# Attention's output, the third norm and the routing, split by batch and moved beside other work

## What was changed

The phases for output, third norm and routing between attention and the last experts are gone. A class holds the same steps by block or by batch. The first batch's steps are called from the loops of attention's last two heads, one per half key tile; the second batch's from the experts' loop, between chunks, while the experts work on the first batch. The token weights of the experts now sit in a ring of 8 chunks (13 before), and SyncE stores and loads them per batch. `M` and `SIDE` are the banks of PSUM used.

```diff
-            o, den, inv = attention_phase(... o_loaded, inverted, x, stats, woT, block_rows, oT, done)
-            output_phase(nc, ps, x, stats, woT, block_rows, sum_rows, sums_stored, o, den, inv,
-                         o_loaded, inverted, oT, done)
-        norm_phase(nc, sem, "n3", ps, x, stats, xnT, ident, gateT, logits)
-        comb_stored = sem("r3_comb_stored")
-        routing_phase(nc, sem, "r3", ps, logits, rank, ident, combT, comb_rows[1], comb_stored)
-        expert_phase(nc, sem, "e3", ps, x, xnT, wgate, wup, wdown, comb_rows[1], comb_stored, ident,
-                     out_dram=out_dram)
+            late = Late(sem, kept, ps, x, stats, xnT, ident, gateT, logits, rank, combT, comb_rows[1], woT,
+                        block_rows, sum_rows, o, den, inv, o_loaded)
+            attention_phase(nc, sem, kept, ps, v, identb, q_head, k_head, vals, q_rows, k_rows, qk_loaded,
+                            qk_stored, sum_rows, sums_stored, late)
+            expert_phase(nc, sem, "e3", ps, x, xnT, wgate, wup, wdown, comb_rows[1], late.comb_stored, ident,
+                         out_dram=out_dram, beside=late, sums_stored=sums_stored)
...
 # expert_phase, TensorE, after up(c) and down(c - 2) (ScalarE and VectorE have the like)
+                    if beside is not None:
+                        beside.beside_pe(pe, blk * CH + c, SIDE)
...
 # expert_phase, SyncE
-            sp.wait_ge(comb_stored, 16 * (NB // 2))
-            for c in range(CH):
-                load(0, c)
+            if beside is None:
+                sp.wait_ge(comb_stored, 16 * (NB // 2))
+            else:
+                sp.wait_ge(sums_stored, 16 * SUM_DMAS * BH + PRIME)
+                beside.load_sums(sp, 1)
+                sp.wait_ge(comb_stored, 16)
+            for n in range(NB * CH):
+                if n >= CW:
+                    sp.wait_ge(weighted, n - CW + 1)
+                if beside is not None and n == BPS * CH:
+                    beside.store_comb(sp, 1)
+                    sp.wait_ge(comb_stored, 16 * 2)
+                load(n)
+                if out_dram is not None and n >= 2 * CH - 1 and n % CH == CH - 1:
+                    store(n // CH - 1)
...
 # attention_phase: at = tail(h, g, half) counts half key tiles from tile 10 of head 30
+    TAIL_FROM = (BH - 2) * KT + LAG + 1
+        return 2 * (h * KT + g - TAIL_FROM) + half
...
+    def tail_pe(self, pe, at, M):
+        if at in (4, 5, 7, 9):
+            blk = (4, 5, 7, 9).index(at)
+            self.spread_out(pe, blk, M + blk % 2, 2)
+        if at in (6, 8, 10, 12):
+            blk = (6, 8, 10, 12).index(at)
+            self.project(pe, blk, M + 2 + blk % 2, 2)
+        if 19 <= at < 19 + BPS:
+            self.turn(pe, at - 19, M + at - 19, BPS)
+        if 22 <= at < 22 + BPS:
+            self.score(pe, at - 22, M + at - 22)
+        if 24 <= at < 24 + BPS:
+            self.turn_back(pe, at - 24, M + at - 24)
+        if 41 <= at < 41 + BPS:
+            self.turn_comb(pe, at - 41, M + at - 41, BPS)
+
+    def tail_act(self, act, at, M):
+        if at == 16:
+            self.root(act, 0)
+        if 20 <= at < 20 + BPS:
+            self.keep_high(act, at - 20, M + at - 20)
+        if 23 <= at < 23 + BPS:
+            self.keep_scores(act, at - 23, M + at - 23)
+        if 25 <= at < 25 + BPS:
+            self.keep_logits(act, at - 25, M + at - 25)
+        if at == 29:
+            self.exps_shared(act, 0)
+            self.exps(act, 0)
...
+    def beside_pe(self, pe, n, S):
+        for i in range(BPS):
+            blk = BPS + i
+            if n == 6 + 2 * i:
+                self.spread_out(pe, blk, S, 1)
+            if n == 8 + 2 * i:
+                self.project(pe, blk, S + 1, 1)
+            if n == 20 + 3 * i:
+                self.turn(pe, blk, S + i % 2, 2)
+            if n == 23 + 3 * i:
+                self.score(pe, blk, S + i % 2)
+            if n == 25 + 3 * i:
+                self.turn_back(pe, blk, S + i % 2)
+            if n == 43 + i:
+                self.turn_comb(pe, blk, S + i % 2, 2)
+
+    def beside_act(self, act, n, S):
+        if n == 17:
+            self.root(act, 1)
...
+        if n == 37:
+            self.exps_shared(act, 1)
+            self.exps(act, 1)
+
+    def beside_dve(self, dve, n, S):
+        if n == 3:
+            self.invert(dve, 1)
+        for i in range(BPS):
+            blk = BPS + i
+            if n == 6 + 2 * i:
+                self.divide(dve, blk, S)
+            if n == 8 + 2 * i:
+                self.add(dve, blk, S + 1)
+            if n == 18 + 3 * i:
+                self.normalize(dve, blk)
+            if n == 21 + 3 * i:
+                self.keep_low(dve, blk, S + i % 2)
+            if n == 43 + i:
+                self.keep_comb(dve, blk, S + i % 2)
+        if n == 15:
+            self.vary(dve, 1)
+        if n == 17:
+            self.invert_root(dve, 1)
+        if 36 <= n < 42:
+            self.route(dve, 1, n - 36)
```

More of the change, by code:

```diff
@@ L563, in expert_phase @@
     rows = [P] * (CH - 1) + [TAIL]
-    cw_loaded = [sem(f"{tag}_cw_loaded{c}") for c in range(CH)]
+    CW = 8
+    cw_loaded = [sem(f"{tag}_cw_loaded{c}") for c in range(CW)]
     pieces = []
@@ L568, in expert_phase, with cw_count @@
         pieces.append([(a, b, (c * P + a) // I) for a, b in zip(cuts, cuts[1:])])
+    def cw_count(n):
+        return 16 * sum(len(pieces[m % CH]) for m in range(n % CW, n + 1, CW))
     with ExitStack() as tmp:
@@ L715, in _, with load, store @@
         def _(sp):
[L716 removed]
+            def load(n):
+                blk, c = divmod(n, CH)
                 for a, b, expert in pieces[c]:
[L719 to L723, removed]
[L724 to L737 removed]
+                    row = comb_rows[expert:expert + 1, blk * BLK:(blk + 1) * BLK]
+                    sp.dma_start(cw[a:b, n % CW, :], row.broadcast_to([b - a, BLK])).then_inc(cw_loaded[n % CW], 16)
+            def store(blk):
+                sp.wait_ge(added, blk + 1 + PRIME)
+                sp.dma_start(out_dram[:, blk * TPB:(blk + 1) * TPB, :],
+                             x[:, blk * TPB:(blk + 1) * TPB, :]).then_inc(stored, 16)
+            if beside is None:
[13 more added lines that the diff above has]
+                    store(n // CH - 1)
+            if out_dram is not None:
+                store(NB - 1)
             if out_dram is not None:
@@ L1244, in turn @@
                     weigh(h, i, g - 1, 1, last)
[L1245 to L1250, removed]
+                    late.tail_pe(pe, tail(h, g, 1), M)
             def pe_next(h, nxt, c, i):
@@ L1304, in _ @@
                 turn(h, h % BUFS, last=(h == BH - 1))
[L1305 to L1313, removed]
+            dve.wait_ge(values_placed, BH)
+            late.tail_dve(dve, M)
 def rows_of(blk):
@@ L1319, in rows_of @@
     return slice(b * ROWS_OF_BATCH, (b + 1) * ROWS_OF_BATCH)
[L1322 to L1339, removed]
@@ L1342, in output_divide @@
[L1342 to L1357, removed]
@@ L1360, in output_phase @@
[L1360 to L1379, removed]
-                if blk > BPS:
-                    output_add(dve, blk - 1, ps, 0, x, stats, done)
-        @block.tensor
-        def _(pe):
-            for blk in range(BPS, NB + 1):
-                if blk < NB:
-                    output_spread(pe, blk, ps, 0, block_rows, inv, inverted, done)
-                if blk > BPS:
-                    output_project(pe, blk - 1, ps, 0, oT, woT, done)
@@ new lines, with __init__, tiles, load_sums @@
+class Late:
+    def __init__(self, sem, kept, ps, x, stats, xnT, ident, gateT, logits, rank, combT, comb_rows, woT,
+                 block_rows, sum_rows, o, den, inv, o_loaded):
+        self.ps, self.x, self.stats, self.xnT, self.ident = ps, x, stats, xnT, ident
+        self.gateT, self.logits, self.rank, self.combT, self.comb_rows = gateT, logits, rank, combT, comb_rows
+        self.woT, self.block_rows, self.sum_rows = woT, block_rows, sum_rows
+        self.o, self.den, self.inv, self.o_loaded = o, den, inv, o_loaded
+        self.inverted = sem("lt_inverted")
+        self.spread = sem("lt_spread")
+        self.divided = sem("lt_divided")
+        self.projected = sem("lt_projected")
+        self.added = sem("lt_added")
+        self.step = sem("lt_step")
+        self.rooted = sem("lt_rooted")
+        self.normed = sem("lt_normed")
+        self.turned = sem("lt_turned")
+        self.high = sem("lt_high")
+        self.low = sem("lt_low")
+        self.scored = sem("lt_scored")
+        self.scored_kept = sem("lt_scored_kept")
+        self.back = sem("lt_back")
+        self.logits_kept = sem("lt_logits_kept")
+        self.chained = sem("lt_chained")
+        self.shifted = sem("lt_shifted")
+        self.exped = sem("lt_exped")
+        self.split = sem("lt_split")
+        self.comb_turned = sem("lt_comb_turned")
+        self.comb_kept = sem("lt_comb_kept")
+        self.comb_stored = sem("lt_comb_stored")
+        NH = NT // BATCH
```

(215 more changed lines are left out.)

37 lines of the change are left out of this document (20 added, 17 removed).

## The computation

```python
def _L0_ffn_ref(hidden_states, ...):
    x = hidden_states.reshape(-1, h)
    logits = jnp.einsum('th,eh->te', x, gate_w)
    probs = jax.nn.softmax(logits.astype(jnp.float32), axis=-1)
    topk_w, topk_i = jax.lax.top_k(probs, K)
    topk_w = topk_w / jnp.sum(topk_w, axis=-1, keepdims=True)
    combine = jnp.sum(jax.nn.one_hot(topk_i, E, dtype=topk_w.dtype) * topk_w[..., None], axis=1)
    g = jnp.einsum('th,ehi->eti', x, w_gate)
    u = jnp.einsum('th,ehi->eti', x, w_up)
    eo = jnp.einsum('eti,eih->eth', jax.nn.silu(g) * u, w_down)
    out = jnp.einsum('te,eth->th', combine, eo)
    sg = jax.nn.sigmoid(jnp.einsum('th,oh->to', x, shared_gate_w))
    so = jax.nn.silu(x @ sw_gate) * (x @ sw_up) @ sw_down
    return (out + sg * so).reshape(b, s, h)
...
    scores = jnp.einsum('bqhd,bkhd->bhqk', q, k)
    attn = jax.nn.softmax(scores.astype(jnp.float32), axis=-1)
    out = jnp.einsum('bhqk,bkhd->bqhd', attn, v).reshape(b, s, HIDDEN)
    return out @ wo.T
...
    x = x + 0.5 * _L0_ffn_ref(_layernorm(x, axis=-1), ...)
    x = x + _L0_attn_ref(_layernorm(x, axis=-1), ...)
    x = x + 0.5 * _L0_ffn_ref(_layernorm(x, axis=-1), ...)
```

## The kernel as it stood

| | |
|---|---|
| median of 3 runs | 1961.12 us |
| profiled execution, its own time | 1963.15 us |
| span of its trace | 1961.4 us |
| TensorE matmuls busy | 1818.1 us (93%) |
| VectorE busy | 1477.8 us (75%) |
| ScalarE busy | 1335.2 us (68%) |
| GpSimd busy | 336.1 us (17%) |
| expert products on VectorE, both mixtures | 208 of 689 ns |
| exponentials on ScalarE | 2048 of 595 ns |

### Its profile

The page is one execution under the profiler, slowest core; times in us unless marked ns, Lnnn a source line. Parts: engine busy times, 40 slices in busy tenths (PEclk is TensorE's granted clock), DMA queues, the critical chain, the costliest instruction groups (busy, mean ns, idle before and its releaser), DMA issues. The chain is left out here.

```text
span 1961.4 us, 36652 instructions
## 1 busy us (share of the span) xinstructions
PE 1818.1 (93%) x14715; PEld 716.9 (37%) x14715; DVE 1477.8 (75%) x1691; ACT 1335.2 (68%) x2497; POOL 336.1 (17%) x408
## 2 busy tenths in 40 slices
PE   5699997859999999999999999999999996599998
PEld 3466664711222222222222222222222222466665
DVE  6333335679999999999999999999999933623333
ACT  2222223614999999999999999999999993322222
POOL 3255551210000000000000000000000000055554
PEclk9899997856999999999999999999999997699999
DMA  4553320220010010010010010010000000085763
GB/s 113 101 131 113 112 80 1 82 95 1 20 32 24 20 34 22 20 36 20 20 37 19 21 36 19 23 34 19 25 32 20 21 27 26 4 157 120 129 112 58
DMA packets 66339, 98.75 MB, mean 50 GB/s; under 512 B 12013, under 2 KB 33330, under 8 KB 66170
## 3 DMA queue, kind: packets, MB, share of 16 engines
q1 hardware_dynamic: 62010, 94.32, 19.4%
q10 hardware_dynamic: 4160, 2.10, 0.4%
HBM read 84.94 MB, written 11.04 MB: 49 GB/s over the span
## 5 line engine op out<-in xcount | busy, mean ns | idle before, releaser
L1280 DVE TENSOR_REDUCE at_mx<-ps 128x1 f32<-128x1024 f32 x1024 | 1165.9, 1214 | 9.6 <-PE ps L1188 7.6
L1145 ACT ACTIVATE at_prob<-ps 128x512 f32<-128x512 f32 x2048 | 1097.7, 595 | 67.3 <-PE ps L1206 22.5
L1216 PE MATMUL ps<-at_prob,vals 128*32 128x256 f32 x8192 | 655.0, 391 | 13.4 <-ACT at_sums L1150 13.4
L1188 PE MATMUL ps<-k_head,q_head 48*128 48x512 bf16 x2048 | 638.9, 392 | 21.6 <-PEq L779 14.7
L1206 PE MATMUL ps<-q_head,k_head 51*128 51x512 bf16 x1924 | 582.8, 382 | 0.3 <-ACT at_prob L1145 0.3
L688 DVE TENSOR_TENSOR e_hidden<-e_part,ps 128x512 f32<-128x512 f32 (+1 forms) x208 | 143.3, 689 | 324.8 <-POOL e_part L665 319.2
L639 ACT ACTIVATE e_silu<-ps 128x512 f32<-128x512 f32 (+1 forms) x208 | 124.4, 598 | 324.9 <-PE ps L597 324.8
L665 POOL TENSOR_TENSOR e_part<-e_silu,e_cw 128x512 f32<-128x512 f32 (+1 forms) x208 | 264.5, 1272 | 371.9 <-ACT e_silu L639 202.3
L1216 PEld LDWEIGHTS ps<-at_prob,vals 128*32 128x32 f32 x8192 | 162.2, 108 | 427.4 <-ACT at_prob L1145 412.7
L1206 PEld LDWEIGHTS ps<-q_head,k_head 51*128 51x128 bf16 x1924 | 117.6, 93 | 403.7 <-ACT at_prob L1145 388.1
L605 PE MATMUL ps<-e_hidden,wdown 128*128 128x512 f32 (+1 forms) x416 | 214.9, 599 | 2.0 <-DVE e_hidden L688 2.0
(11 more groups left out here) (171 smaller groups left out, 926.8 us busy)
## 6 DMA issues: line engine op xcount, KB each, us to landing
e_cw<-comb_rows SPq DMA_DIRECT2D x80, 256.0 KB, 4.2
e_cw<-comb_rows SPq DMA_DIRECT2D x32, 224.0 KB, 6.1
e_cw<-comb_rows SPq DMA_DIRECT2D x32, 192.0 KB, 5.1
q_head<-q_rows SPq DMA_DIRECT2D x64, 96.0 KB
k_head<-k_rows SPq DMA_DIRECT2D x64, 96.0 KB
e_cw<-comb_rows SPq DMA_DIRECT2D x32, 160.0 KB, 4.4
e_cw<-comb_rows SPq DMA_DIRECT2D x48, 96.0 KB, 3.8
e_cw<-comb_rows SPq DMA_DIRECT2D x32, 128.0 KB, 6.2
```

The costliest lines, as they stand in the source:

```text
L1145: act.activation(prob[:, g % PROBS, c, :], ps[:, S + bank(i, g, c, last), :], ACT.Exp).then_inc(exped, 1)
L1188: one = pe.matmul(ps[:, at, :], q[i][HALF:HALF + KR, (j // CHUNKS) * P:(j // CHUNKS + 1) * P], k[i][HALF:HALF + KR, c * BLK:(c + 1) * BLK] ...
L1216: done_one = pe.matmul(ps[32 * j:32 * j + 32, O, half * HALF_BLK:(half + 1) * HALF_BLK], vals[i][:, g, :], prob[:, g % PROBS, 2 * half + j ...
L1280: dve.tensor_reduce(mx[i][:, j // 2, j % 2:j % 2 + 1], ps[:, at:at + 2, :].rearrange("p a t -> p (a t)"), AX.X, ALU.max).then_inc(max_redu ...
```

## Expected

The prediction took the kernel as serial between attention's last sums and a full expert stream, with TensorE setting the experts' pace. It summed -80.8 + 13 + 20 + 21 = -27 us, 1961 - 27 = 1934 us, range 1920 to 1950.

## Timing with the edit

The edit saved 1.3% of the run time.

The changed kernel took 1934.84 us (median; 1930.88 to 1939.28, 4 runs) against 1961.09 us before: a ratio of 0.9865, 95% interval 0.9841 to 0.9889, or 26.3 us less. The prediction was 1934 us.

The account below looks back on a forecast made before the run.

Parts of the forecast that it names:

- The serial stretch of 80.8 us: From attention's last sums to a full expert stream: output, norm and routing run serially, costing about 80.8 us, mostly removed.
- The last heads, estimated at 13 us: Attention's last heads grow by new transposes, scores, 5.4 us of copies and two ScalarE table loads: 13 us.
- The round trip of the second batch's sums, priced at 14 + 6 us: Between attention and experts: waiting for sums and first weights costs about 14 us, the clock falling again some 6 more.
- The experts, priced at 21 us: Expert loop: inserted TensorE work of 3.9 x 4 = 15.6 us, plus 5 us for VectorE's reciprocal and table loads overrunning.
- The way to slower: In-order waits stall 46 expert chunks by 0.7 us each (32 us), last heads grow 15 us more: 1981 us; slower 0.04.

## Looking back

### Why the prediction was right, and what its sum did not show

**The main cause.** The change makes the kernel faster because the second batch's output, norm and routing no longer stand between attention and the experts: from the last sums of attention to a full expert stream it is 16.45 us where it was 80.8, and about 38 of these 64 us come back as longer last heads and longer experts. With only the first batch's steps moved and the second's left as a phase of their own, the kernel took 1969.64 us, 1.0047 of the kernel before; with both moved 1934.84 us. So the second half of the change is worth 34.8 us, and the first half by itself costs about 9 (31.5 and 5.3 us by the traces of the table below). The first half is still needed: the experts can only start early on a batch whose routing is done.

**Where the time lies.** Three distances of the traces, in us:

| | before | first batch moved | both moved |
|---|---|---|---|
| last maxima to last sums of attention | 58.1 | 76.1 | 76.1 |
| last sums to a full expert stream | 80.8 | 68.1 | 16.45 |
| expert stream to the end | 238.5 | 238.5 | 258.6 |

Moving the second batch takes 51.7 us out of the middle and puts 20.1 us into the experts. Moving the first takes 12.7 us out of the middle and puts 18 us into the last heads.

**The serial stretch of 80.8 us: the step was right.** The prediction read it as 15.0 us without any TensorE work and then phases in series, and 16.45 us of it are left. That most of this was waiting and not a low clock was tried on the kernel with only the first batch moved: ten matmuls whose result nobody reads, ahead of its serial output, raised the granted clock there from 0.50 to 0.90, which shortened the output from 17.2 to 10.6 us and the whole stretch by 4.5. In norm and routing the clock stayed low, and its share was not measured; an estimate from TensorE's 16.0 us of busy time there puts it at some 8 us at most. Together that is less than half of the 34.8.

**The last heads, estimated at 13 us: too small.** Attention ended 17.5 us later. The prediction's estimate counted copies, transposes, scores and two table loads, each by its own time. What it left out is what TensorE does behind a stop. ScalarE spent 2.8 us on one square root of 0.21 us between two table loads of 1.28 us, and TensorE stood still for 2.47 us. The granted clock fell from 1.00, which is 2.4 GHz, to means of 0.61 and 0.59 in the next two windows, which hold time at 0.50 or 1.2 GHz, and eight weighings went from 0.64 to 1.08 us. With a copy in the root's place the clock stayed at 1.00, and the stretch from the last maxima to the end of attention was 7.6 us shorter. It was then 10.3 us longer than before the change (68.4 against 58.1), close to the estimated 13 less the 2.8 of root and loads: the missing term is the clock behind the stop. The Trainium skill, "ScalarE: Activation LUTs", section "What ACT_TABLE_LOAD costs", gives about 1283 ns for the load itself, and the trace agrees with 1.28 us. It adds a drain of about 1380 ns to each switch; here the whole switch, from the end of one activation to the start of the next, is 1.3 us, so the measured number stands. The Trainium skill, "TensorE: Matmul & The Clock Gate", section "HAM oscillation — how this bites in real kernels", tells of a matmul loop that waits for DMA in every turn, longer than here, and starts each next turn at the lower clock. Here the shorter stop of 2.47 us was already followed by the lower clock, and stops of 0.81 and 1.04 us among the experts were not.

**The round trip of the second batch's sums, priced at 14 + 6 us: the wait was right, the clock too dear.** The prediction put 14 us on the wait for sums and weights and 6 on a clock that falls again. The first product came 15.65 us after the last sums. Of these, 6.5 us are the order in the queue: with the weights of four chunks issued ahead of the sums the first product came after 9.1 us (3.7 of the 6.5 us were then given back, as the reciprocal waited for the later sums). The clock cost hardly anything: the fourth product started 7.52 us after the first, against 3 x 2.24 = 6.72 us in the full stream, so 0.8 us and not 6. The first two chunks' gate and up matmuls did run at the lower clock, but were over before the weights landed. In the serial output before, the clock stayed at 0.50 for 15 us; here the experts' matmuls are back at their full speed within 4 us of their new start (the first six take 2.93 us, the next six 1.38). Why it came back so much sooner here was not tried.

**The experts, priced at 21 us: right, with two errors that cancel.** They grew by 20.1 us. The prediction counted 3.9 us of TensorE's own work for each of four blocks and 5 us of waits. The pieces are dearer, about 4.2 us per block by the starts in the trace (1.05 for spreading, 0.97 for projection, 1.10 for scores, 1.05 for three sets of transposes): three score matmuls take 1.10 us between chunks and not half of a chunk's 1.38. The waits are smaller, about 2 us: TensorE idled 0.81 us behind the reciprocal of 3.35 us on VectorE, 0.24 us behind the square root and 1.04 us behind the exponentials' two table loads. With every inserted TensorE piece done twice the kernel took 1951.48 us, 16.6 us more, which shows that most of the 20 us is TensorE's work and not waiting. Pieces and waits make some 19 of the 20.1 us; the last 1.3 stay unexplained.

**The way to slower did not come.** The prediction feared that engines working in order would wait for each other's inserted pieces in every chunk. The pieces on TensorE lie two to three chunks behind the step that feeds them, and the trace has no regular wait there.

**What the sum hid.** -80.8 + 17.5 + 16.45 + 20.1 is -26.75 us, and the spans differ by 26.8. The terms missed by +4.5 (last heads), -3.6 (round trip) and -0.9 us (experts), which cancel: the mechanism was right, but that the total came out within 1 us was luck. The sum also treated the change as one. A sum by half would have had to ask what half a routing costs: its chain of some twenty dependent VectorE operations took 10.7 us for all tokens and 8.2 us for half of them. That was missed again in the expectation for the first half alone (1954 us expected, 1969.64 measured).

### What to carry to other kernels

When a serial stretch is split so that parts hide beside other work, price each part twice: what it takes out of the stretch, where a chain of small dependent operations shrinks little with the size (8.2 us for half against 10.7 for all), and what it adds to its new host if that host's engines are already balanced. A part may be a loss by itself and still be the condition for the gain of another. Beside a full TensorE stream, the inserted TensorE pieces cost their whole time here, while VectorE's and ScalarE's cost only what overran their slack, 2.1 us in three stops. The exception is a stop that lowers the clock, as the one of 2.47 us did in the last head.

### What the runs showed of the hardware that was not expected

One table switch pair on ScalarE (2.8 us with the root) cost 7.6 us, because TensorE, idle for 2.47 us behind it, ran the next 15 us or so mostly at the lower of its two clocks. A stop of 2.94 us, in the kernel with four chunks' weights ahead of the sums, was followed by a mean clock of 0.67 in the next window of 10 us; stops of 0.81 and 1.04 us among the experts left it at 1.00. And the clock's way back differed: in the serial output it stayed at 0.50 for 15 us, in the experts of the changed kernel it was back within 4 us of the restart after a gap of 6.91 us. What makes the difference was not tried.
